# Three fp32r products of high and low parts in place of f32 products in some steps of a DLRM interaction kernel

**Profiler page.** One profiled execution on the slowest core, in us unless ns is written; L12 is line 12 of the kernel. 1 busy time (PEld: TensorE's weight loads), 2 busy tenths in 40 slices (PEclk: granted clock), 3 DMA queues, 4 the chain that ended last, 5 costly groups with the idle time before them and its releaser, 6 DMA issues.

```text
span 251.3 us, 1701 instructions; the slowest of 8 cores (248.8 to 251.3 us)
## 1 busy us (share of the span) xinstructions
PE 220.1 (88%) x569; PEld 98.7 (39%) x569; DVE 155.5 (62%) x151; ACT 44.9 (18%) x81; POOL 91.7 (36%) x84
## 2 busy tenths in 40 slices
PE   0007979999999989998999899999999999989956
PEld 0003434443444434443444344434443654334535
DVE  3105286469279916978945999759865774753010
ACT  2012131031213011402150203210301131010021
POOL 3777654447456874868871800000000000000000
PEclk9999999999999899999999999899899999999985
DMA  6914402897399579699879959975990000000000
GB/s 150 299 43 77 90 5 81 249 299 247 81 247 283 160 225 258 226 243 305 257 180 261 313 183 272 300 284 149 298 333 15 0 3 0 0 0 0 0 0 0
DMA packets 23383, 40.30 MB, mean 160 GB/s; under 512 B 3481, under 2 KB 5290, under 8 KB 23247
## 3 DMA queue, kind: packets, MB, share of 16 engines
q1 hardware_dynamic: 17588, 35.04, 45.2%
q10 hardware_dynamic: 3227, 4.50, 5.7%
q0 software_dynamic: 2560, 0.66, 4.1%
HBM read 37.39 MB, written 2.80 MB: 160 GB/s over the span
## 4 chain that ended last, share of the span: by engine, by line
PE 87%; POOL 3%; ACT 3%; DVE 2%; issue 2%; DMA 1%; ACTq 0%
PE ps L334 77%; PE ps L321 4%; POOL rows L294 3%; PE ps L372 2%; ACT relus L462 2%; DMA rows<-tables,idx 1%; PE ps L365 1%; PE ps L313 1%; PE ps L314 1%; PE ps L352 1%; PE ps L378 1%; DVE z L569 0%; ACT parts L424 0%; ACT hid L476 0%; DVE feats L604 0%
## 5 line engine op out<-in xcount | busy, mean ns | idle before, releaser
L334 PE MATMUL ps<-z,w1s 128*128 128x512 f32 (+1 forms) x320 | 148.2, 607 | 5.4 <-ACT relus L462 3.9
L294 POOL DMA_INDIRECT rows<-tables,idx x80 | 91.4, 1143 | 52.3 <-DVE z L569 33.2
L334 PEld LDWEIGHTS ps<-z,w1s 128*128 128x128 f32 (+1 forms) x320 | 60.3, 193 | 80.9 <-issue 66.5
L569 DVE TENSOR_TENSOR z<-rots,y 128x1024 f32<-128x1024 f32 x66 | 78.4, 1219 | 18.0 <-PE ps L334 18.0
L334 PE MATMUL ps<-z,w0s 117*128 117x512 f32 x112 | 51.2, 597 | 0.0
L334 PEld LDWEIGHTS ps<-z,w0s 117*128 117x128 f32 x112 | 21.3, 192 | 24.5 <-issue 22.2
L569 DVE TENSOR_TENSOR z<-ps,y 128x1024 f32<-128x1024 f32 x14 | 17.0, 1216 | 15.9 <-PE ps L321 10.3
L569 DVE TENSOR_TENSOR z<-rots 117x1024 f32<-117x1024 f32 (+1 forms) x20 | 21.2, 1083 | 8.4 <-issue 5.1
L313 PE MATMUL ps<-ep,selb 128*128 128x512 bf16 x8 | 3.3, 412 | 20.4 <-DVE ep L587 20.4
L569 DVE TENSOR_TENSOR z<-ps,rots 117x1024 f32<-117x1024 f32 (+1 forms) x12 | 12.8, 1088 | 11.6 <-issue 4.4
L453 ACT ACTIVATE y<-ps,bias 64x512 f32<-64x512 f32 x16 | 10.9, 682 | 40.8 <-PE ps L334 32.6
(11 more groups left out here) (27 smaller groups left out, 45.9 us busy)
## 6 DMA issues: line engine op xcount, KB each, us to landing
rots<-copies SPq DMA_DIRECT2D x40, 768.0 KB, 10.9
copies<-rots ACTq DMA_DIRECT2D x7, 234.0 KB
w1s<-w_all SPq DMA_DIRECT2D x1, 1280.0 KB, 11.1
rows<-tables,idx POOLq DMA_INDIRECT x80, 5.4
rots<-copies SPq DMA_DIRECT2D x5, 256.0 KB, 13.7
copies<-rots ACTq DMA_DIRECT2D x7, 156.0 KB
sels<-sel_slots ACTq DMA_DIRECT2D x1, 640.0 KB, 8.5
top<-wt ACTq DMA_DIRECT2D x1, 512.0 KB, 4.2
```

Of the source, the lines that this page charges most:

```text
L294: pool.indirect_dma_start(rows[:, t, j * D:(j + 1) * D], None, tables, bass.IndirectOffsetOnAxis(ap=idx[:, at:at + 1], axis=0))\
L334: last = nc.tensor.matmul(accs[layer], weights, z[0:r, n % NZ, c, :], start=first_step and c == 0, stop=final and c == len(chunks(layer, i ...
L569: nc.vector.tensor_tensor(z[0:r, n % NZ, 0:w, :], operand, factor.unsqueeze(1).to_broadcast([r, w, COLS]), ALU.mult).then_inc(z_made, 1)
```

**Old kernel.**

- time, median of 3 runs: 254.21 us (253.99 to 254.46)
- the profiled execution: 253.09 us, span of the slowest core 251.3 us
- TensorE matmuls busy: 220.1 us (88% of the span)
- VectorE busy: 155.5 us (62%)
- ScalarE busy: 44.9 us (18%)
- the chain that ended last: TensorE 87%, GpSimd 3%, ScalarE 3%, VectorE 2%
- granted TensorE clock, slowest core: 0.971 of full speed

**Task.**

```python
e = jnp.stack([tbl_f[ids[:, f]] for f in range(39)], axis=1)          # (2048, 39, 16)
def _cin_layer(h, h0, W, b):
    z = jnp.einsum('bhd,bmd->bhmd', h, h0).reshape(B, -1, D)
    return jax.nn.relu(jnp.einsum('oc,bcd->bod', W, z) + b[None, :, None])
y0 = _cin_layer(e, e, W0, b0)                                         # 39*39 -> 128
direct1 = _cin_layer(y0[:, :64, :], e, W1, b1)                        # 64*39 -> 128
z = jnp.sum(jnp.concatenate([y0[:, 64:, :], direct1], axis=1), axis=-1)
h = jnp.concatenate([z, dense_ctx], axis=1)
h = jnp.maximum(h @ W_top1 + b_top1, 0.0)
h = jnp.maximum(h @ W_top2 + b_top2, 0.0)
y = h @ W_top3
```

**Modification.** Steps 4, 6 and 8 of layer 1 of tiles 2 to 7 no longer multiply f32 by f32. ScalarE copies `z` to an fp32r tile (the high part), VectorE subtracts that from `z` (the low part, two steps later in its order), and TensorE adds three fp32r products a chunk: low weights by high z, high weights by low z, high by high. The weights are split once, at the start. Each of `zh` and `zl` has two buffers. The rest stays f32.

```diff
+SPLIT, SPLIT_TILES, NZH, LOW_LAG = (4, 6, 8), range(2, NT), 2, 2
+SPLIT_SLOTS = [s for i in SPLIT for s in (2 * i, 2 * i + 1)]
...
+        zh = sb("zh", [128, NZH, 2, COLS], f32r)
+        zl = sb("zl", [128, NZH, 2, COLS], f32r)
+        w1h = sb("w1h", [128, len(SPLIT_SLOTS), L1], f32r)
+        w1l = sb("w1l", [128, len(SPLIT_SLOTS), L1], f32r)
...
+                if n in split_rank:
+                    pe.wait_ge(w_low, 1)
+                    pe.wait_ge(zl_made, split_rank[n] + 1)
+                    for c, s in enumerate(chunks(layer, i)):
+                        high, low = split_weights(s)
+                        zh_of, zl_of = zh[:, split_rank[n] % NZH, c, :], zl[:, split_rank[n] % NZH, c, :]
+                        nc.tensor.matmul(accs[1], low, zh_of, start=False, stop=False)
+                        nc.tensor.matmul(accs[1], high, zl_of, start=False, stop=False)
+                        last = nc.tensor.matmul(accs[1], high, zh_of, start=False, stop=False)
+                    last.then_inc(w_done, 1)
+                    return
...
-            def prepare(t):
+            def prepare(t, highs=((), (), ())):
+
                 for n in range(PARTS):
+                    for i in highs[n]:
+                        high_part(t - 3, i)
                     round_part(t, n)
+
+            def high_part(t, i):
+                n = number[(t, 1, i)]
+                k = split_rank[n]
+                act.wait_ge(z_made, n + 1)
+                if k >= NZH:
+
+                    act.wait_ge(w_done, split_steps[k - NZH] + 1)
+                nc.scalar.activation(zh[:, k % NZH, :, :], z[:, n % NZ, :, :], ACT.Copy).then_inc(zh_made, 1)
...
+            act.wait_ge(w1_in, 16)
+            for k, i in enumerate(SPLIT):
+                last = nc.scalar.activation(w1h[:, 2 * k:2 * k + 2, :], w1s[:, 2 * i:2 * i + 2, :], ACT.Copy)
+            last.then_inc(w_high, 1)
...
+            for i in SPLIT:
+                high_part(2, i)
             layer0_out(3)
...
             for t in range(3, NT):
-                if 6 <= t + 3 < NT:
-                    prepare(t + 3)
-                if t == MLP_T:
+                if t == 3:
+                    prepare(6, highs=((), SPLIT[:2], ()))
+                    high_part(3, SPLIT[2])
+                elif t == 4:
+                    prepare(7, highs=((), SPLIT[:2], SPLIT[2:]))
+                elif t == MLP_T:
                     dense_in(0)
+                    high_part(t, SPLIT[0])
                     mlp_out(0, 0)
+                    high_part(t, SPLIT[1])
+                    high_part(t, SPLIT[2])
+                else:
+                    for i in SPLIT:
+                        high_part(t, i)
                 if t + 1 < NT:
                     layer0_out(t + 1)
...
+            def low_part(n):
+                k = split_rank[n]
+                dve.wait_ge(zh_made, k + 1)
+                if k >= NZH:
+                    dve.wait_ge(w_done, split_steps[k - NZH] + 1)
+                nc.vector.tensor_tensor(zl[:, k % NZH, :, :], z[:, n % NZ, :, :],
+                                        zh[:, k % NZH, :, :].bitcast(f32), ALU.subtract).then_inc(zl_made, 1)
...
                     pair_products(n)
+                    if n - LOW_LAG in split_rank:
+                        low_part(n - LOW_LAG)
                     n += 1
+                    if (t, p) == (0, 5):
+                        dve.wait_ge(w_high, 1)
+                        for k, i in enumerate(SPLIT):
+                            last = nc.vector.tensor_tensor(w1l[:, 2 * k:2 * k + 2, :], w1s[:, 2 * i:2 * i + 2, :],
+                                                           w1h[:, 2 * k:2 * k + 2, :].bitcast(f32), ALU.subtract)
+                        last.then_inc(w_low, 1)
...
+            for m in range(n - LOW_LAG, n):
+                if m in split_rank:
+                    low_part(m)
             last_sum(1)
```

More of the change, by code:

```diff
@@ L123, in dlrm_cin_program @@
                      sel_bent, sel_slots, copies, out):
-    f32, bf16, i32 = mybir.dt.float32, mybir.dt.bfloat16, mybir.dt.int32
+    f32, f32r, bf16, i32 = mybir.dt.float32, mybir.dt.float32r, mybir.dt.bfloat16, mybir.dt.int32
     ALU, ACT = mybir.AluOpType, mybir.ActivationFunctionType
@@ L128, in dlrm_cin_program @@
     psum_rank = {n: k for k, n in enumerate(n for n, step in enumerate(order) if in_psum(*step))}
+    split_steps = [n for n, (t, layer, i) in enumerate(order) if layer and t in SPLIT_TILES and i in SPLIT]
+    split_rank = {n: k for k, n in enumerate(split_steps)}
     users = psum_users()
@@ L214, in dlrm_cin_program @@
         z_made = sem("z_made")
+        zh_made = sem("zh_made")
+        zl_made = sem("zl_made")
+        w_high = sem("w_high")
+        w_low = sem("w_low")
         w_done = sem("w_done")
@@ L245, in rots_in, with split_weights @@
             return run_sems[j][t % 2], 16 * sum(by_dma(k, j) for k in range(t % 2, t + 1, 2))
+        def split_weights(s):
+            at = SPLIT_SLOTS.index(s)
+            return w1h[:, at, :], w1l[:, at, :]
         def rows_by_d(t):
@@ L524, in _ @@
             for t in range(3, NT):
-                if 6 <= t + 3 < NT:
-                    prepare(t + 3)
-                if t == MLP_T:
+                if t == 3:
[4 more added lines that the diff above has]
+                elif t == MLP_T:
                     dense_in(0)
+                    high_part(t, SPLIT[0])
                     mlp_out(0, 0)
+                    high_part(t, SPLIT[1])
[3 more added lines that the diff above has]
+                        high_part(t, i)
                 if t + 1 < NT:
                     layer0_out(t + 1)
-                if 6 <= t + 3 < NT:
+                if t in (3, 4):
                     base_out(t + 3)
```

**After the run.** New time over old: 1.0635, so slower.

| | before | after |
|---|---|---|
| time, median of 6 runs each | 254.15 us (253.09 to 255.04) | 270.26 us (268.99 to 271.68) |
| ratio, 95% interval | | 1.0635 (1.0596 to 1.0674): slower |
| span of the slowest core | 251.3 us (core 0) | 267.2 us (core 7) |
| granted TensorE clock of that core | 0.971 | 0.956 |

The account below looks back on a forecast made before the run. The prediction took TensorE to bound the kernel from about 45 to 234 us. Stalls of 14.8 us less 7.7 us gained made 254.2 + 7.1 = 261.3 us, lowered to 259.5 us for overlap or cushioning, range 251.0 to 264.5.

Parts of the forecast that it names:

- the slow clock of the matmuls themselves: TensorE's matmuls: the prediction's sum of 14.8 us lost and 7.7 us gained has no term for a slower clock.
- the 14.8 us of the sum: All TensorE stalls in tiles 2, 3, 4 and 6: 2 x 2.5 + 3.6 + 3.1 + 2.3 + 0.8 us lost.
- The waits in tiles 2 and 3: TensorE waits for step 6's low part, made only after step 8's product: about 2.5 us in each tile.
- the low part of step 8: Tiles 2 and 3: made behind products of step 9 and the next tile's step 0; about 2.0 and 1.6 us.
- step 4 of tile 2: Its low part would follow step 6's product at 107.0 us; TensorE wanted step 4 at 103.9 us: 3.1 us more.
- The wait in tile 4: TensorE's base of tile 7 waits for a rounded part behind step 8's high part: 2.3 us.
- that in tile 6: Layer outputs queue behind high parts ahead of the perceptron: may lose 0.8 us.
- The fp32r product: TensorE's split chunks: if fp32r streams like bf16, three products take 0.65 us against 0.86; 36 chunks give back 7.7 us.
- The cushion: Some TensorE stalls overlap or are cushioned by VectorE's lead, so 259.5 us is taken in place of 261.3 us.
- The rival that VectorE keeps enough lead for the waits to vanish: TensorE's waits vanish but for some 2 us, giving about 248.5 us; chance of faster 0.19.

**Why the kernel became slower, and where the prediction went wrong.**

**The main cause.** TensorE, which had run almost without gaps, waits 16.0 us for parts that come late: 12.8 us for low parts in tiles 2 and 3, 2.27 us for the base of tile 7, 0.90 us for the perceptron in tile 6. The change took 16.1 us more (254.15 to 270.26 us, ratio 1.0635, 1.0596 to 1.0674). With the same parts made but TensorE waiting for none and multiplying f32, the kernel lost 4.3 us instead of 16.1. With the waits kept and f32 products it lost 22.1 us. With only the low part moved one step earlier it lost 8.4 us. With the split only in tiles 5 to 7, where no step waits for a low part, the kernel was slightly faster than before (ratio 0.9934, 0.9894 to 0.9973).

**Where the forecast of 259.5 us went wrong.** That the change loses, and that it loses by TensorE's waits, was right. The forecast was 10.8 us short. The largest part, 4.9 us, is a term that the prediction put at nothing without a reason: the slow clock of the matmuls themselves, of which 3.2 us is half clock behind two of the waits (1.7 us of the 4.9 are not shown to be new). The rest are three sizes: 2.3 us that the waits are longer than the 14.8 us of the sum, 1.8 us that three fp32r products give back less, and 1.8 us taken off for a cushion that was not there.

**The waits in tiles 2 and 3: foreseen, with their sizes.** Steps 8 and 9 of these tiles are replicated by TensorE into PSUM, and VectorE's product of step 8 stands ahead of the low part of step 6, which TensorE wants right behind the replication. The prediction said 2.5 us in each tile; the trace has 2.54 and 2.54 us. For the low part of step 8, 2.0 and 1.6 us were said, 1.96 and 2.22 us measured. As the prediction writes its sum, three VectorE operations of 1.17 us and 0.6 us of start against a step of 1.72 us, it makes 2.4 us; it comes to 2.0 us only when the 0.43 us in which TensorE is busy with the replication is taken off too (the replication starts at 116.60 us, the product at 117.25 us). In tile 3 a transpose of 0.7 us stands before the product of step 9, which the sum missed. For step 4 of tile 2, 3.1 us was said and 3.56 us measured.

**The wait in tile 4 and that in tile 6: foreseen.** In tile 4 the prediction has this chain: ScalarE's high part of step 8 waits for one of two buffers until TensorE has done step 4, and the last rounded part of tile 7 stands behind it. 2.3 us was said, 2.27 us measured. For tile 6, where layer outputs queue behind high parts ahead of the perceptron, 0.8 us was said and 0.90 us measured. With all parts made and TensorE waiting for none, both waits stay (2.49 and 0.55 us), so they come from ScalarE's order and not from low parts.

**The fp32r product: a term mis-sized.** The prediction took an fp32r product to cost the bf16 product's 0.215 us, and so 7.7 us back in all. The records of fp32r products are 0.233 us apart at full clock, and an f32 step with a split step takes 3.11 us against 3.44 us for two f32 steps. That is 0.33 us for a step of two chunks and 5.9 us for 18 steps; set against the run with the waits kept and f32 products it is 5.3 to 6.0 us. Each fp32r weight load shows 0.19 us, a bf16 one 0.10 us; whether that makes the 0.02 us was not tried. The Trainium skill, "FP8 and Floating Point Precision", section "TensorE Precision Notes", says that true FP32 takes four passes through the array; the trace before agrees, with two records of 0.43 us a chunk, four times a bf16 product of 0.215 us.

**The clock: the step that failed.** The prediction's sum counted the idle time alone and priced every matmul at full clock. These windows of after lie right behind the first wait of tile 2 (107.39 us), in tile 3 (138.28 us), behind the wait of tile 4 (174.19 us) and in the tail; the column before the last two is the granted clock:

```profile
107.39:112.00 4.61, 4.61 (x11) 2.92 (x12) 0.99 (x1) 0.00 (x0) 2.75 (x2) 0.66 0.73 194
138.28:142.44 4.16, 4.16 (x12) 2.27 (x11) 0.86 (x2) 0.34 (x1) 0.94 (x1) 0.81 0.71 197
174.19:180.68 6.49, 6.49 (x16) 3.56 (x17) 6.49 (x6) 2.09 (x3) 0.00 (x0) 0.74 0.40 148
253.19:267.20 14.01, 8.55 (x34) 6.02 (x33) 1.01 (x1) 2.54 (x8) 0.00 (x0) 0.64 0.00 0
```

The same work of before, for tile 2, tile 3 and the tail:

```profile
103.90:107.33 3.43, 3.43 (x9) 1.43 (x8) 3.17 (x3) 2.05 (x3) 2.64 (x3) 1.00 0.44 114
133.48:137.34 3.86, 3.86 (x11) 1.62 (x10) 2.64 (x3) 0.00 (x0) 0.94 (x1) 1.00 0.98 288
238.15:251.30 13.15, 7.76 (x34) 5.31 (x32) 1.01 (x1) 2.54 (x8) 0.00 (x0) 0.69 0.00 0
```

Two things lie in these windows. The first is half clock behind waits. After 3.56 us of idle the fp32r records are 0.43 us apart (1.2 GHz) and not 0.233 us (2.4 GHz); the granted clock is 0.50 from 107.40 to 110.10 us, and again from 175.50 to 178.50 us, behind the wait of 2.27 us that ended at 174.19 us. The matmuls there lost 1.5 and 1.7 us, 3.2 us together. Behind the other waits of this core the clock stayed at 1.00, behind 2.54 us of idle too. Between 100 and 185 us every one of the eight cores of after shows at least two such stretches; no core of the kernel before shows one there, nor does any core of the run with the split only in tiles 5 to 7 or of the run with the parts made and no wait. With the waits kept and f32 products all eight cores show at least one (0.67 to 0.70 in the windows behind three waits of the slowest core). So it is the idling and not the fp32r products. The Trainium skill, "TensorE: Matmul & The Clock Gate", section "What's actually happening", says that the throttled state is the default and that activity releases it; the trace agrees, with half the clock right behind the longest wait (0.50 from 107.40 to 110.10 us) and the full clock while TensorE went on working (1.00 from 110.50 us).

The second is a clock of 0.81, between the two levels, and it is not behind waits: TensorE had worked without a gap since 125.21 us when the clock fell to 0.81 at 138 us. On the slowest core of after this happens three times (from 138, 165.5 and 192 us) and costs 3.2 us; on the slowest core of before it happens three times too (from 82, 155 and 178 us) and costs 3.1 us. What brings it is not shown; no core of the four kernels of the experiments has such a stretch. It moves time from one tile to another, but the change did not add it.

With the busy time at a clock c losing (1 - c) of its length, the slow clock from tile 2 on costs 9.5 us after and 4.6 us before, 4.9 us more: 3.2 us of half clock behind waits, 1.0 us because only two of the three stretches at 0.81 of before lie there, and 0.7 us in the tail. The tail's share is not shown to come from the change, as the run with the split only in tiles 5 to 7 has the slow clock just as early there, without a wait for a part.

**The cushion: a deduction that did not come.** The prediction's own sum was 261.3 us, and it took 1.8 us off because stalls might overlap or be cushioned by VectorE's lead. They did not: in steps 6 and 8 of tiles 2 and 3 VectorE has no lead, since it waits for TensorE's replication itself (4.25 and 2.26 us in tile 2), and the waits add up. The rival that VectorE keeps enough lead for the waits to vanish falls in tiles 2 to 4; in tiles 5 to 7 no step waits for a low part.

**The sum that the runs give.** Waits 16.0 us by their marks and about 1.1 us more from start to start (seven times 0.16 us), slow clock 4.9 us, fp32r products -5.9 us: 16.1 us, and 16.1 us was measured. By tiles, from the start of layer 1 of one tile to the next, the two traces differ by +9.2 us in tile 2, +5.0 us in tile 3, +3.0 us in tile 4, -1.0 us in tile 5, 0.0 us in tile 6 and -0.1 us in tile 7 with the tail. The two profiles are of different cores, so that the sum closes to a tenth is partly luck.

**What to carry to other kernels.**

Where two engines already take turns on an item (one replicates, the other multiplies), work that is put behind the next item in one engine's order becomes a wait of the other, whatever that engine's busy share is; walk through both orders around each such place before adding the busy times. When a saturated TensorE begins to wait, reckon also with matmuls at half clock behind some of the waits: here it came behind two of seven waits on the slowest core, 3.2 us on top of 16.0 us of waiting. A clock that falls without a wait ahead of it is another matter: look whether the kernel before has it too. A split of f32 into three fp32r products paid about 0.16 us a chunk of 512 columns, so one wait of 2.5 us eats the gain of some 15 chunks.

**What the runs showed of the hardware.**

- An fp32r product of 128 x 128 by 512 columns takes 0.233 us back to back at full clock, against 0.215 us for bf16 and 0.86 us for f32.
- ScalarE's copy of 128 x 1024 from f32 to fp32r took 1.06 us, and VectorE's subtraction with an fp32r output 1.22 us, the time of an f32 product of the same size.
- TensorE's granted clock fell to 0.50 behind waits of 3.56 and 2.27 us and stayed at 1.00 behind two waits of 2.54 us on the same core, so the length of the wait alone does not tell; the two falls cost 1.5 and 1.7 us.
- The granted clock was 0.81 for some microseconds, on the slowest cores with no wait of TensorE ahead, on cores 0 to 3 of the kernel before and on cores 2 to 7 of the kernel after, and on no core of the four kernels of the experiments.
- A wait that is taken away can come back further on: with the low part one step earlier, the wait for the base of tile 7 went from 2.27 to 4.31 us.
